# Value-bias differences: made once as 16 rows and spread from DRAM, instead of made for each unit on all partitions

## What was changed

- `vb_in` is loaded once, as 16 rows on 16 partitions (2 KB each), on ScalarE's queue. GpSimd subtracts once (`vb_less`), ScalarE stores the 16 rows in DRAM (`vb_kept`, 16 KB).
- From there a unit's row is spread onto 128 partitions (128 KB), straight into `v_bias`. The first three units go on ScalarE's queue, after its wait for the store; the rest on SyncE's, where the loads of `raw_vb` stood. `raw_vb` and GpSimd's 16 subtractions are gone.
- `v_bias` has eight buffers, not four. A buffer is filled again once VectorE has used it.
- GpSimd's `x_bias` addition waits for the `xn` of the layer norm of the same place, from the third norm on.

```diff
--- before.py
+++ after.py
@@ -66,7 +66,7 @@
         0, 1, 0, 1, 0, 0, 0, 0, 0, 0, 0, 0, 0, 0, 0, 0, 0, 0, 0, 0]],
     "POOL": [[2, 0, 2], [5, 0, 1], [0, 2], [2, 0, 1], [0, 0, 0]]}
 MLP_PARTS = 4
-RING_KV, RING_VB = 8, 4
+RING_KV, RING_VB = 8, 8
 RING_Q, RING_O = 8, 8
 
 
@@ -105,7 +105,7 @@
         w_up, w_down = sb("w_up", [P, KD, FF]), sb("w_down", [P, NF, D])
 
         raw_kv = sb("raw_kv", [P, RING_KV, 4 * D])
-        raw_vb = sb("raw_vb", [P, RING_VB, 2, 2 * HD1])
+        vb_rows, vb_less = sb("vb_rows", [UNITS, 2, 2 * HD1]), sb("vb_less", [UNITS, 2 * HD1])
         v_bias = sb("v_bias", [P, RING_VB, 2 * HD1])
         keys = [sb("keys0", [P, EARLY_UNITS, 2, SP])]
         vals = [sb("vals0", [P, EARLY_UNITS, KT, 2 * HD1])]
@@ -152,8 +152,8 @@
         bank += [ctx.enter_context(nc.psum_tensor(f"bank{i}", [P, 2 * S], f32)) for i in range(QUAD, 8)]
 
 
-        d_x, d_x1, d_const, d_vec, d_row0, d_rows, d_enc, d_wq, d_wk, d_wv, d_mask, d_mask1, d_w0 = (sem(n) for n in (
-            "d_x", "d_x1", "d_const", "d_vec", "d_row0", "d_rows", "d_enc", "d_wq", "d_wk", "d_wv", "d_mask", "d_mask1", "d_w0"))
+        d_x, d_x1, d_vbr, d_vbw, d_const, d_vec, d_row0, d_rows, d_enc, d_wq, d_wk, d_wv, d_mask, d_mask1, d_w0 = (sem(n) for n in (
+            "d_x", "d_x1", "d_vbr", "d_vbw", "d_const", "d_vec", "d_row0", "d_rows", "d_enc", "d_wq", "d_wk", "d_wv", "d_mask", "d_mask1", "d_w0"))
         d_wkv, d_up, d_fc, d_out = (sem(n) for n in ("d_wkv", "d_up", "d_fc", "d_out"))
         d_kv, d_vb = [sem(f"d_kv{i}") for i in range(RING_KV)], [sem(f"d_vb{i}") for i in range(RING_VB)]
         d_q, d_o = [sem(f"d_q{i}") for i in range(RING_Q)], [sem(f"d_o{i}") for i in range(RING_O)]
@@ -234,6 +234,8 @@
         PART = ("self", "cross")
         WIDE = ("wide", "last")
 
+        vb_kept = nc.dram_tensor("vb_kept", (UNITS, 2 * HD1), f32).ap()
+
         block = ctx.enter_context(nc.Block())
 
 
@@ -248,10 +250,13 @@
                 sp.dma_start(raw_kv[:, u % RING_KV, :], kv_in[u]).then_inc(d_kv[u % RING_KV], 16)
 
             def load_vb(u):
+
+                if u == 3:
+                    sp.wait_ge(d_vbw, 16)
                 if u >= RING_VB:
-                    sp.wait_ge(vb_diff, u - RING_VB + 1)
-                sp.dma_start(raw_vb[:, u % RING_VB, :, :], vb_in[u:u + 1].rearrange("a (c m) -> a c m", c=2).to_broadcast(
-                    [P, 2, 2 * HD1])).then_inc(d_vb[u % RING_VB], 16)
+                    sp.wait_ge(f_val, 2 * (u - RING_VB) + 2)
+                sp.dma_start(v_bias[:, u % RING_VB, :], vb_kept[u:u + 1, :].to_broadcast([P, 2 * HD1])).then_inc(
+                    d_vb[u % RING_VB], 16)
 
             def load_q(v):
                 if v >= RING_Q:
@@ -272,7 +277,6 @@
                     sp.dma_start(mask[0][:, :], mask_self).then_inc(d_mask, 16)
             for u in range(3):
                 load_kv(u)
-                load_vb(u)
             blocks(w_ao[:, :, :], w_ao_in).then_inc(d_w0, 16)
             blocks(w_kv[:, :, :], w_kv_in).then_inc(d_wkv, 16)
             sp.dma_start(rows[:, 0, :], row_in[:, 0, :].to_broadcast([P, D])).then_inc(d_row0, 16)
@@ -331,13 +335,6 @@
 
         @block.gpsimd
         def _(pool):
-            room, filled = places("POOL"), [0]
-
-            def more():
-                for _ in range(next(room)):
-                    value_bias(filled[0] + 1)
-                    filled[0] += 1
-
             def layer_norm(c):
                 t = ln_tile(c)
                 pool.wait_ge(ln_mv, c + 1)
@@ -352,14 +349,9 @@
                 else:
                     pool.wait_ge(d_rows, 16)
                     pool.wait_ge(x_new, r)
+
+                    pool.wait_ge(ln_xn, KT + r)
                 pool.tensor_tensor(x_bias[:, :], x_acc[:, 0, :], rows[:, r, :], ALU.add).then_inc(xb_new, 1)
-
-            def value_bias(u):
-                pool.wait_ge(d_vb[u % RING_VB], 16 * (u // RING_VB + 1))
-                if u >= RING_VB:
-                    pool.wait_ge(f_val, 2 * (u - RING_VB) + 2)
-                pool.tensor_tensor(v_bias[:, u % RING_VB, :], raw_vb[:, u % RING_VB, 0, :], raw_vb[:, u % RING_VB, 1, :],
-                                   ALU.subtract).then_inc(vb_diff, 1)
 
             pool.memset(zeros[:, :], 0.0).then_inc(zeroed, 1)
             pool.memset(neg_half[:, :], -0.5).then_inc(init, 1)
@@ -369,27 +361,20 @@
             pool.wait_ge(init, 1)
             for c in range(KT):
                 layer_norm(c)
-            value_bias(0)
+            pool.wait_ge(d_vbr, 16)
+            pool.tensor_tensor(vb_less[:, :], vb_rows[:, 0, :], vb_rows[:, 1, :], ALU.subtract).then_inc(vb_diff, 1)
             for a, part in enumerate(PART):
-                more()
                 if a == 0:
                     add_bias(0)
                 layer_norm(a + 2)
-                more()
                 add_bias(a + 1)
-                more()
 
             layer_norm(4)
-            more()
             add_bias(3)
-            more()
 
             for ph, part in enumerate(WIDE):
-                more()
                 layer_norm(5 + ph)
-                more()
                 add_bias(4 + ph)
-                more()
 
 
         @block.scalar
@@ -407,6 +392,7 @@
 
             act.dma_start(const[:, :], consts).then_inc(d_const, 16)
             act.dma_start(vec[:, :], vec_in).then_inc(d_vec, 16)
+            act.dma_start(vb_rows[:, :, :], vb_in.rearrange("u (c m) -> u c m", c=2)).then_inc(d_vbr, 16)
             act.wait_ge(init, 1)
             load_table(ACT.Exp)
             act.wait_ge(d_vec, 16)
@@ -471,6 +457,9 @@
             for c in range(KT):
                 layer_norm(c)
             queries(0)
+
+            act.wait_ge(vb_diff, 1)
+            act.dma_start(vb_kept, vb_less[:, :]).then_inc(d_vbw, 16)
             for m in range(KD):
                 project_keys(0, m)
 
@@ -482,6 +471,9 @@
             for a, part in enumerate(PART):
                 if a == 0:
                     encoder()
+                    act.wait_ge(d_vbw, 16)
+                    for u in range(3):
+                        act.dma_start(v_bias[:, u, :], vb_kept[u:u + 1, :].to_broadcast([P, 2 * HD1])).then_inc(d_vb[u], 16)
                     project_values(0)
                 more()
                 for q in range(QUADS0):
@@ -605,7 +597,7 @@
             def unit_value(h):
 
                 u, r, p = h // 2, h % 2, 2 * h + 1
-                dve.wait_ge(vb_diff, u + 1)
+                dve.wait_ge(d_vb[u % RING_VB], 16 * (u // RING_VB + 1))
                 dve.wait_ge(f_mm, p + 1)
                 dve.tensor_tensor(unit_vals(u)[:, r, :], fill_bank(p)[:, 0:S], v_bias[:, u % RING_VB, :],
                                   ALU.add).then_inc(f_val, 1)
```

## The computation

```python
kh = (kv_in @ wk + bk).reshape(b, t, H, K)
vh = (kv_in @ wv + bv).reshape(b, t, H, K)
kh = jnp.concatenate([kh, jnp.broadcast_to(bias_k, (b, 1, H, K))], axis=1)
vh = jnp.concatenate([vh, jnp.broadcast_to(bias_v, (b, 1, H, K))], axis=1)
logits = jnp.einsum('bqhk,bthk->bhqt', qh, kh) / scale
weights = jax.nn.softmax(logits, axis=-1)
ctx = jnp.einsum('bhqt,bthk->bqhk', weights, vh).reshape(b, q_len, H * K)
return ctx @ wo + bo
```

## Baseline

| | before |
|---|---|
| time, median of 3 runs | 187.09 us (186.41 to 188.5) |
| time of the profiled execution | 188.05 us |
| its span, the slowest core; all cores | 186.3 us; 184.0 to 186.3 us |
| granted TensorE clock | 1.0 on every core |
| busy: PE, DVE, ACT, POOL | 176.3, 88.0, 97.0, 22.6 us |
| DMA | 29.36 MB, 158 GB/s |
| `raw_vb` loads | 16 of 256 KB, 12.2 us from issue to landing |
| `raw_kv` loads | 16 of 512 KB, 12.0 us |
| `vec`, `const` (ScalarE's queue) | 90 KB 4.4 us, 68 KB 3.3 us |
| `v_bias` subtractions on POOL | 16, 739 ns each, 11.7 us |
| `xn` on DVE, 7 times | 405 / 784 / 807 ns (least, median, most) |

### Profiler output for the unedited kernel

How to read it: one execution, slowest core, us unless ns; L and a number is a source line. 1 busy time by engine, 2 the same in 40 slices (tenths; PEclk the granted TensorE clock), 3 DMA queues, 4 the chain that set the end, 5 groups by cost and what they waited for, 6 DMA issues and landing times.

```text
span 186.3 us, 3591 instructions; the slowest of 8 cores (184.0 to 186.3 us)
## 1 busy us (share of the span) xinstructions
PE 176.3 (95%) x1194; PEld 152.3 (82%) x1194; DVE 88.0 (47%) x288; ACT 97.0 (52%) x258; POOL 22.6 (12%) x46
## 2 busy tenths in 40 slices
PE   7898879999999999998999999999999999999794
PEld 7776558888787887976989999988898899988692
DVE  1546971243996136024673354450646664650400
ACT  3145796243699552623365564475335565676250
POOL 3301310015122003032101010000400000000300
PEclk9999999999999999999999999999999999999999
DMA  4899999989991007889997478258600088000000
GB/s 107 225 202 320 292 261 308 244 291 293 155 325 65 0 4 127 140 262 294 190 331 293 76 132 278 82 147 193 174 0 5 0 224 212 20 0 0 4 0 28
DMA packets 16194, 29.36 MB, mean 158 GB/s; under 512 B 1456, under 2 KB 7344, under 8 KB 16176
## 3 DMA queue, kind: packets, MB, share of 16 engines
q1 hardware_dynamic: 15888, 28.97, 57.7%
q10 hardware_dynamic: 288, 0.16, 0.4%
HBM read 29.00 MB, written 0.13 MB: 156 GB/s over the span
## 4 chain that ended last, share of the span: by engine, by line
PE 63%; DVE 4%; issue 2%; ACT 2%; POOL 1%; DVEq 0%; ACTq 0%; POOLq 0%
PE bank L826 10%; PE bank L823 9%; PE quad L1022 8%; PE quad L1035 7%; PE bank L1069 7%; PE bank L1057 6%; PE quad L999 4%; PE bank L1007 4%; PE quad L1044 4%; DVE tm L662 1%; PE bank L908 1%; PE quad L1057 1%; PE bank L893 1%; DVE x_acc L616 1%; POOL rstd L346 1%
## 5 line engine op out<-in xcount | busy, mean ns | idle before, releaser
L826 PE MATMUL bank<-raw_kv,encT 128*128 128x256 f32 x128 | 33.5, 384 | 0.8 <-DVE vals L610 0.8
L823 PE MATMUL bank<-encT,raw_kv 128*128 128x256 f32 x128 | 33.4, 383 | 0.9 <-DMA raw_kv<-in_kv 0.9
L426 ACT ACTIVATE keys<-bank,vec 128x256 f32<-128x256 f32 x32 | 15.2, 474 | 24.4 <-PE bank L823 24.4
L826 PEld LDWEIGHTS bank<-raw_kv,encT 128*128 128x128 f32 x128 | 22.8, 190 | 5.0 <-DVE vals L610 1.6
L823 PEld LDWEIGHTS bank<-encT,raw_kv 128*128 128x128 f32 x128 | 22.7, 190 | 4.9 <-issue 2.3
L725 DVE TENSOR_REDUCE nm<-quad 128x1 f32<-128x257 f32 x32 | 13.6, 425 | 26.3 <-PE quad L1035 26.2
L534 ACT ACTIVATE pt<-quad 128x256 f32<-128x256 f32 x32 | 12.3, 385 | 20.0 <-PE quad L1044 20.0
L610 DVE TENSOR_TENSOR vals<-bank,v_bias 128x256 f32<-128x256 f32 x32 | 13.3, 415 | 17.5 <-PE bank L826 14.8
L1022 PE MATMUL quad<-hT,raw_q 128*128 128x128 f32 x128 | 19.6, 276 | 0.0
L1069 PE MATMUL bank<-raw_o,c 128*128 128x256 f32 x64 | 19.3, 384 | 0.0
L540 ACT ACTIVATE pr<-quad,nm 128x257 f32<-128x257 f32 x32 | 15.1, 473 | 7.8 <-DVE nm L725 7.8
(11 more groups left out here) (92 smaller groups left out, 240.6 us busy)
## 6 DMA issues: line engine op xcount, KB each, us to landing
raw_kv<-in_kv SPq DMA_DIRECT2D x16, 512.0 KB, 12.0
raw_vb<-in_vb SPq DMA_DIRECT2D x16, 256.0 KB, 12.2
raw_q<-in_q SPq DMA_DIRECT2D x16, 256.0 KB, 6.1
raw_o<-in_o SPq DMA_DIRECT2D x16, 256.0 KB, 6.3
w_up<-in_w SPq DMA_DIRECT2D x1, 1024.0 KB, 16.5
w_down<-in_w SPq DMA_DIRECT2D x1, 1024.0 KB, 21.0
w_up<-in_wf SPq DMA_DIRECT2D x4, 256.0 KB, 3.8
w_down<-in_wf SPq DMA_DIRECT2D x4, 256.0 KB, 4.5
```

Source lines behind the costliest of these rows:

```text
L426: act.activation(unit_keys(u)[:, r, 0:S], fill_bank(p)[:, 0:S], ACT.Identity, bias=col("bk", 2 * u + r), scale=1.0).then_inc(f_key, 1)
L823: last = pe.matmul(dst, w[:, at], encT[:, k, :], start=(k == 0), stop=(k == KD - 1))
L826: last = pe.matmul(dst, encT[:, k, r * P:(r + 1) * P], w[:, at], start=(k == 0), stop=(k == KD - 1))
```

## Timing with the edit

Slower: a run takes 2.7% more time than it did.

The changed kernel takes 192.31 us in the median of four runs (191.83 to 192.83), beside 186.92 us for the kernel before in the same session. The ratio is 1.027, 95% interval [1.022, 1.032]: 2.7% slower, where 185.5 us had been forecast.

A forecast was written before the change was run, and what follows sets the result against it. TensorE was taken to bound the kernel, busy for 176.3 of 186.3 us, so only ending its few waits counts. The three places sum to 0.8 + 0.4 + 0.4 = 1.6 us: 187.1 - 1.6 = 185.5 us, range 184.4 to 187.0.

The forecast's parts named there:

- the first of the three places: Start of the self attention: first spread lands near 17, VectorE gains about 1.2 us, of which 0.8 us reaches TensorE.
- The strongest rival: Self attention: full transfer engines land the store at 15 us, ScalarE evicts narrow values 2 us late; 188.3 us, no own chance.
- The other two places: Last and fifth layer norms: xn no longer slowed by x_bias on GpSimd beside it, 0.4 us gained at each.
- That GpSimd's 16 subtractions do not count: GpSimd's 16 subtractions (11.7 us) and half of the bias traffic were taken as mostly not on TensorE's path.

## Looking back

### Why the prediction was wrong

**The main cause.** In the changed kernel the row for the first value travels three times instead of once (load, store, spread), each leg issued when the one before it has landed, and the spread falls into the stretch in which the transfer engines are full of weights that SyncE issued ahead of need. The store of 16 KB took 6.4 us and the spread of 128 KB 9.5 us, so on the slowest core the row was in place at 24.8 us instead of 18.9 us, and VectorE, with the self attention's work in program order behind that value, stood idle for 7.91 us. By the median of eight cores the first value came 6.2 us later and the first residual sum 6.0 us later; the kernel took 192.31 us, not 186.92 us. With the first three rows alone brought the old way it took 185.85 us (ratio 0.992 to the kernel before in the same session). With the loads behind the third unit's weights held back until the first spread was down, the spreads took 4.6 us, the kernel took 187.25 us (ratio 0.996), and the first residual sum came 1.4 us later than before instead of 6.0 us: some 4.6 us of the delay went with the loads that had crowded the spread, and 1.4 us are left with the detour. The store took 6.2 us even so, so that those loads slowed the store is not shown.

**The step that failed** is the first of the three places from which the forecast added up its 1.6 us, the start of the self attention: it had the store go out near 10 us and be down near 13, ScalarE issue the spreads in a gap of 2.40 us before 14.91 us, the first spread land near 17, and VectorE come 1.2 us ahead. The store was issued at 8.86 us, earlier than forecast, and down at 15.29 us; the spread landed at 24.8 us. ScalarE's three issues, for which no time was put, took 3.28 us. The durations were taken from the first transfers of ScalarE's queue (3.3 and 4.4 us), which ran when almost nothing else had been issued. The queue was its own; the engines behind it were not. The profile of the kernel before had `raw_vb` and `raw_kv` at 12 us, and for the spread those rows were the ones to use. This place was put at a gain of 0.8 us and was a loss of 6.0 us.

The gain itself stood on one core. VectorE's wait of 1.90 us for the first `v_bias` is that of the slowest core, and on the seven others it was 0 to 0.94 us, so an earlier row had little to give there. By its own rows the arithmetic does not fit either: a row down at 17 us would have let VectorE go on 1.9 us earlier, at 17 instead of 18.89 us, and not 1.2 us.

The Trainium skill says it in "DMA: Bandwidth & Descriptors", section "Issuing engines are not separate DMA queues": transfers that different engines start run on the same 16 DMA engines and interleave, so another issuing engine only saves issue time. The runs agree: on the slowest core of each kernel the spreads took 9.5 to 11.5 us from ScalarE's queue and, with GpSimd issuing them, 9.0 to 11.0 us from GpSimd's.

**The strongest rival** that the prediction named, full transfer engines and a late store that hold ScalarE, had the direction right and put 188.3 us, still 4.0 us short, and it held the wrong wait for decisive. It foresaw a store at 15 us (15.29 us) and ScalarE late with the narrow values by 2 us (it was 3.7 us). With GpSimd issuing the spreads instead, ScalarE was on time at 14.89 us and the ratio stayed at 1.029. What decided was VectorE's wait for the spread (7.13 us there), for which the rival had no term beyond the 0.8 us.

**The other two places** held in the traces. Both are layer norms in which `xn` no longer runs beside GpSimd's `x_bias`. At the last norm 0.4 us was forecast, and TensorE's wait fell from 1.23 to 0.84 us. At the fifth norm 0.4 us was forecast, and TensorE's wait for the value fell from 0.82 to 0.43 us. With that ordering as the only change the kernel came to a ratio of 0.9955 [0.991, 1.000], just short of clear. **That GpSimd's 16 subtractions do not count** held nearly: in the changed kernel the stretch behind the first residual sum is 1.1 us shorter, with the ordering alone 0.65 us. The other 0.45 us is the nearest to a price for the subtractions, their transfers and the four buffers more; which of them gave it was not separated.

### What to carry to other kernels

Price a transfer by the rows of the same stretch, not of the same queue: at the start of this kernel 68 KB landed in 3.2 us, and from 15 us on the same queue took 9.5 to 11.5 us for 128 KB, but 4.6 us with the later loads held back. A detour over DRAM has at least two landings in series, so it is safe for the units whose data are wanted late and wrong for the first ones. Where an early result must use it, hold back the loads that are not needed yet; one wait on SyncE's queue gave back 4.6 of 6.0 us here. And look at the wait that is to be shortened on every core: here 1.90 us on the slowest stood beside 0 to 0.94 us on the others. And when several engines are late at once, follow the longest wait: TensorE's 3.64 us for ScalarE vanished and came back as 5.95 us two steps later.

### What the runs showed of the hardware that was not expected

- An issue is not free while the engines are full. Three issues of 128 KB by ScalarE took 3.28 us in the changed kernel (1.52 to 3.57 us over the eight cores) and 1.32 us with the later loads held back (1.31 to 1.33 us).
- A transfer of 16 KB to DRAM took 6.4 us from issue to landing. With the later loads held back, two of which (768 KB) the changed kernel had issued ahead of the store, it still took 6.2 us. Which part of that is the write to DRAM and which the loads issued earlier was not separated.
- `xn` takes 0.41 us alone and 0.80 us beside `x_bias` on GpSimd, both on whole 128x256 tiles. In the changed kernel it took 0.70 us at 7.16 us, beside the subtraction of 16 partitions alone (7.00 to 7.72 us): few partitions slow it as well. In both cases it ended some 0.15 us behind GpSimd's instruction (175.13 after 174.98 us, 7.86 after 7.72 us). The Trainium skill states in "GPSIMD Engine Reference", section "Specifications", that GpSimd shares its SBUF interfaces with VectorE and contends with instructions in a 2-port mode or with two SBUF inputs. That `xn` slows beside GpSimd agrees; `xn` has one tensor input, and no row here shows whether it runs in such a mode.
